# Four-tile products, the rest of x split once for four blocks, squares three blocks ahead, and loads whose outermost dimension is the field

**Trace summary.** How to read it: one execution, slowest core, us unless ns; L and a number is a source line. 1 busy time by engine, 2 the same in 40 slices (tenths; PEclk the granted TensorE clock), 3 DMA queues, 4 the chain that set the end, 5 groups by cost and what they waited for, 6 DMA issues and landing times.

```text
span 1177.8 us, 15148 instructions
## 1 busy us (share of the span) xinstructions
PE 1065.0 (90%) x3843; PEld 731.5 (62%) x3843; DVE 962.7 (82%) x853; ACT 748.0 (64%) x1671; POOL 963.4 (82%) x386
## 2 busy tenths in 40 slices
PE   6479989999898998999999898999998998999998
PEld 2246666666666666666666666666665676666665
DVE  2557898888888888888889789888879888889888
ACT  1255676576676676676576576667667667667664
POOL 1177988888988888988888888888888898898872
PEclk8779999999999999999999999999999999999999
DMA  4454565554554555555565455455455455455542
GB/s 128 124 147 128 150 152 136 145 152 133 142 149 136 138 153 135 140 150 134 139 154 147 129 149 146 134 147 150 131 143 152 131 147 148 131 145 154 132 76 47
DMA packets 87395, 162.08 MB, mean 138 GB/s; under 512 B 7880, under 2 KB 9192, under 8 KB 87208
## 3 DMA queue, kind: packets, MB, share of 16 engines
q1 hardware_dynamic: 86296, 161.02, 52.4%
q10 hardware_dynamic: 1040, 0.51, 0.2%
HBM read 93.96 MB, written 0.39 MB: 80 GB/s over the span
## 4 chain that ended last, share of the span: by engine, by line
POOL 48%; issue 17%; SPq 15%; DMA 14%; DVE 3%; POOLq 1%; PE 0%; ACT 0%; ACTq 0%; DVEq 0%
POOL sql L339 18%; POOL rot L323 11%; DMA x<-x_rows 11%; POOL al L352 10%; SPq L215 8%; POOL xz L334 5%; POOL xzs L346 4%; SPq L254 2%; SPq L223 2%; SPq L219 2%; DMA hid<-y0r 2%; DVE bl L544 1%; DVE za L529 1%; DMA za<-w_far 1%; DMA rot<-x_rows 1%
## 5 line engine op out<-in xcount | busy, mean ns | idle before, releaser
L438 ACT ACTIVATE bh<-zb 128x1024 fp32r<-128x1024 f32 x256 | 261.4, 1021 | 368.9 <-DVE zb L538 365.5
L529 DVE TENSOR_TENSOR za<-xb,hid 128x1024 f32<-128x1024 f32 x256 | 311.3, 1216 | 151.8 <-DMA hid<-y0r 151.8
L339 POOL TENSOR_TENSOR sql<-rot,sqh 128x2048 fp32r<-128x2048 f32 x61 | 279.6, 4584 | 104.0 <-ACT sqh L393 104.0
L538 DVE TENSOR_TENSOR zb<-xb,hid 128x1024 f32<-128x1024 f32 x256 | 315.5, 1232 | 14.5 <-DVE bl L544 2.2
L544 DVE TENSOR_TENSOR bl<-zb,bh 128x1024 fp32r<-128x1024 f32 x256 | 312.7, 1221 | 14.7 <-ACT bh L438 13.9
L323 POOL TENSOR_TENSOR rot<-x,rot 128x2048 f32<-128x2048 f32 x62 | 285.7, 4608 | 35.8 <-DMA x<-x_rows 35.3
L649 PE MATMUL y<-za,w1n 128*128 128x512 f32 x640 | 300.6, 600 | 0.0
L352 POOL TENSOR_TENSOR al<-za,ah 128x1024 fp32r<-128x1024 f32 (+1 forms) x128 | 236.2, 1845 | 29.4 <-ACT ah L431 20.3
L629 PE MATMUL y<-bh,w1h 128*128 128x512 f32 x512 | 228.6, 447 | 0.0
L629 PE MATMUL y<-bh,w1l 128*128 128x512 f32 x512 | 203.9, 398 | 0.0
L649 PEld LDWEIGHTS y<-za,w1n 128*128 128x128 f32 x640 | 124.0, 194 | 106.8 <-issue 91.9
(11 more groups left out here) (48 smaller groups left out, 1133.1 us busy)
## 6 DMA issues: line engine op xcount, KB each, us to landing
rot<-x_rows SPq DMA_DIRECT2D x256, 256.0 KB
hid<-y0r SPq DMA_DIRECT2D x256, 256.0 KB, 7.0
x<-x_rows SPq DMA_DIRECT2D x64, 256.0 KB
rot<-x_rows SPq DMA_DIRECT2D x128, 64.0 KB, 8.2
za<-w_tiles SPq DMA_DIRECT2D x1, 1024.0 KB, 8.6
za<-w_near ACTq DMA_DIRECT2D x1, 256.0 KB, 3.0
out<-sums SPq DMA_DIRECT2D x1, 256.0 KB, 2.0
za<-w_far ACTq DMA_DIRECT2D x1, 192.0 KB, 4.2
```

Of the source, the lines that this page charges most:

```text
L339: done(nc.gpsimd.tensor_tensor(sql[:, n % SQ_RING], rot[:, n % 2], sqh[:, n % SQ_RING], ALU.subtract), s_square_low, splits0_done(n, past))
L438: nc.scalar.activation(bh[:, unit(b, v) % B_RING], zb_of(b, v), ACT.Copy).then_inc(s_b_high, 1)
L529: nc.vector.tensor_tensor(za[:, u % Z_RING], fields, hid8[:, b % HID_RING, 0:2, :], ALU.mult).then_inc(s_a, 1)
L538: nc.vector.tensor_tensor(zb_of(b, v), fields, hid8[:, b % HID_RING, 2:4, :], ALU.mult).then_inc(s_b, 1)
```

**Old kernel.**

| what | us |
| --- | --- |
| time, median of 3 runs | 1179.16 (1177.87 to 1180.94) |
| the profiled execution: time / span | 1179.82 / 1177.8 |
| PE (TensorE matmul) busy | 1065.0 (90% of the span) |
| POOL (GpSimd) busy | 963.4 (82%) |
| DVE (VectorE) busy | 962.7 (82%) |
| ACT (ScalarE) busy | 748.0 (64%) |
| mean granted TensorE clock | 0.97 |
| DMA | 162.08 MB, 138 GB/s |

**Task.**

```python
# x: (512, 32, 64); w0: (128, 1024); w1: (128, 2048)
z = einsum('bhd,bfd->bhfd', hidden, x)        # all products of a hidden row and a field
y = relu(einsum('bcd,oc->bod', z, w) + b)     # layer 0: hidden = x; layer 1: hidden = y[:, :64]
out = concatenate([y0[:, 64:], y1], axis=1).sum(-1)
```

**Modification.** VectorE forms four tiles in one instruction (128x2048), for each of four groups v of fields; v = 0 and 2 go to PSUM (now one buffer of four banks), v = 1 and 3 to SBUF. Four tiles are now native and twelve split. The copies and low parts are in halves of two tiles. The sum of layer 1 is taken by ScalarE in the accumulator of its relu. `xz` and its split are made once for four blocks from an own load of x (`xq`, `xm`), and four DMAs lay the parts out as the matmul's operand (`xs`). Squares run three blocks ahead. In the loads of x, the field is the outermost dimension and the rotation the inner one, with layer 0's weight rows permuted on the host to match. Layer 0's hidden and direct output rows alternate, so the sums of layer 0 go over all 128 partitions, and the copies of hidden rows read every eighth partition.

```diff
-rows = bass.AP(x_rows.tensor, x_rows.offset, [[0, KK], [N, F], [1, N]])              # x4
+rows = bass.AP(x_rows.tensor, x_rows.offset, [[N, F], [0, KK], [1, N]])
-rows = bass.AP(x_rows.tensor, x_rows.offset + KK * j * N, [[N, KK], [N, F], [1, N]])  # rot
+rows = bass.AP(x_rows.tensor, x_rows.offset + KK * j * N, [[N, F], [N, KK], [1, N]])
...
+def load_xq(g, past):                       # sync, once for four blocks
+    if g >= 1:
+        sp.wait_ge(s_xql, GROUP * g + past)
+    for c in range(2):
+        cols = bass.ds((GROUP * g + 2 * c) * C + C * past, 2 * C)
+        rows = bass.AP(x_rows.tensor, x_rows.offset, [[N, F], [0, 2], [1, N]])
+        sp.dma_start(xq[2 * F * c:2 * F * (c + 1)], rows[:, :, cols]).then_inc(s_xq_in, 16)
+        sp.dma_start(xm[2 * F * c + 1:2 * F * (c + 1):2], x_rows[16:16 + F, cols]).then_inc(s_xq_in, 16)
+def copy_xs(g, past):
...
+    for c in range(2):
+        first = (GROUP * g + 2 * c) % XS_RING
+        for part, half in ((xqh, c), (xql, 1 - c)):
+            sp.dma_start(xs[2 * F * half:2 * F * (half + 1), first:first + 2].bitcast(F32),
+                         part[2 * F * c:2 * F * (c + 1)].bitcast(F32)).then_inc(s_xs_in[first // 2], 16)
...
-    copies = y0r[q * H:(q + 1) * H, :].unsqueeze(1).broadcast_to([H, G, C])
+    copies = y0r[4 * (q % 2) + 2 * (q // 2):P:G, :].unsqueeze(1).broadcast_to([H, G, C])
...
 def iteration(b, past):                     # sync
+    n, m = b + AHEAD, b + SQ_AHEAD          # AHEAD, SQ_AHEAD = 2, 3
+    if b % GROUP == 0 and 2 <= b // GROUP + 2 < GROUPS:
+        load_xq(b // GROUP + 2, past)
+    if b % GROUP == 0 and 1 <= b // GROUP + 1 < GROUPS:
+        copy_xs(b // GROUP + 1, past)
+    if 0 <= n <= LAST:
+        copy_y0(n, past)
+    if 2 <= m + 2 <= LAST and b >= -SQ_AHEAD:
+        load(m + 2, past)
...
 def iteration(b, past):                     # gpsimd
+    m = b + SQ_AHEAD
+    if b >= 1:
+        low_a(b - 1, 3, past)
+    if SQUARES_DVE <= m <= LAST:
+        square(m, past)
+    if b >= 0:
+        low_a(b, 1, past)
+    if b % GROUP == 2 and 1 <= b // GROUP + 2 < GROUPS:
+        rest(b // GROUP + 2, past)
+    if b % GROUP == 3 and 1 <= b // GROUP + 2 < GROUPS:
+        xq_low(b // GROUP + 2, past)
+    if NATIVE0 <= m <= LAST:
+        square_low(m, past)
...
+def sum1(b, i, past):                       # scalar; on vector before, one TENSOR_REDUCE
+    act.wait_ge(s_a_used, a_done(b, 3, past))
+    cols = slice(i * D, (i + 1) * D)
+    nc.scalar.activation(y1r[:, cols], y1_of(b)[:, cols], ACT.Relu, bias=bias1[:, :],
+                         accum_out=sums1[:, bass.ds(b * SB + i + SB * past, 1)]).then_inc(s_sum1, 1)
...
 def iteration(b, past):                     # scalar
+    n, m = b + AHEAD, b + SQ_AHEAD
+    if b >= 0:
+        high_b(b, 0, 0, past)
+        high_b(b, 0, 1, past)
+        high_a(b, 1, past)
+    if b >= 1:
+        for i in range(SB):
+            sum1(b - 1, i, past)
+    if NATIVE0 <= m <= LAST:
+        square_high(m, 0, past)
+        square_high(m, 1, past)
+    if b >= 0:
+        high_b(b, 2, 0, past)
+        high_b(b, 2, 1, past)
+        high_a(b, 3, past)
+    if b % GROUP == 2 and 1 <= b // GROUP + 2 < GROUPS:
+        xq_high(b // GROUP + 2, past)
+    if 0 <= n <= LAST:
+        relu0(n, past)
...
+        for i in range(SB):
+            sum0(n, i, past)
...
+def form(b, v, past):                       # vector
+    if v == 0:
+        dve.wait_ge(s_hid_in[b % 2], landed(4, b, past))
+    dve.wait_ge(s_xb, m_done(b, v, past))
+    if v % 2 and b >= 1:
+        dve.wait_ge(s_a_used, a_done(b - 1, v, past))
+    elif v % 2 == 0 and (b, v) != (0, 0):
+        dve.wait_ge(s_bl, halves_done(b, v - 2, 1, past))
+    to = za[:, v // 2] if v % 2 else zb[:, :]
+    fields = xb[:, v % 2].unsqueeze(1).broadcast_to([P, QUARTERS, C])
+    nc.vector.tensor_tensor(to, fields, hid8[:, b % 2], ALU.mult).then_inc(s_m, 1)
...
 def iteration(b, past):                     # vector
+    for v in (0, 2):
+        form(b, v, past)
+        form(b, v + 1, past)
+        low_b(b, v, 0, past)
+        low_b(b, v, 1, past)
...
 def iteration(b, past):                     # tensor
+    n = b + AHEAD
+    if b >= 0:
+        broadcast(b, 2, past)
+        high_terms(b, 0, past)
+        broadcast(b, 3, past)
+        whole(b, 1, past)
+        high_a(b, 1, past)
+        low_terms(b, 0, past)
+    if 0 <= n <= LAST:
+        layer0(n, past)
+    if b >= 0:
+        low_a(b, 1, past)
+    if 0 <= b + 1 <= LAST:
+        broadcast(b + 1, 0, past)
+    if b >= 0:
+        high_terms(b, 2, past)
+    if 0 <= b + 1 <= LAST:
+        broadcast(b + 1, 1, past)
+    if b >= 0:
+        whole(b, 3, past)
+        high_a(b, 3, past)
+        low_terms(b, 2, past)
+        low_a(b, 3, past)
```

More of the change, by code:

```diff
@@ L37 @@
 QUARTERS = HID // H
[L38 to L42, removed]
+GROUP = 4
+XS_RING = 2 * GROUP
+SPLIT_TILES = tuple((v, q) for v in (0, 2) for q in range(QUARTERS)) + tuple((v, q) for v in (1, 3) for q in (2, 3))
+WHOLE_TILES = tuple((v, q) for v in (1, 3) for q in (0, 1))
+AHEAD, SQ_AHEAD = 2, 3
 NATIVE0 = 3
@@ L74, in cin_kernel @@
     LAST = NB - 1
[L78 to L89, removed]
+    GROUPS = NB // GROUP
     ctx = ExitStack()
@@ L147, in cin_kernel @@
         s_first_rot_in = sem("s_first_rot_in")
-        s_rot16_in = [sem("s_rot16_in0"), sem("s_rot16_in1")]
-        s_hid_a_in = [sem("s_hid_a_in0"), sem("s_hid_a_in1")]
-        s_hid_b_in = [sem("s_hid_b_in0"), sem("s_hid_b_in1")]
+        s_hid_in = [sem("s_hid_in0"), sem("s_hid_in1")]
+        s_xq_in = sem("s_xq_in")
+        s_xs_in = [sem(f"s_xs_in{i}") for i in range(XS_RING // 2)]
         s_first_squares = sem("s_first_squares")
[L152 to L158, removed]
+        s_sq, s_sqh, s_sql = sem("s_sq"), sem("s_sqh"), sem("s_sql")
+        s_rest, s_xqh, s_xql = sem("s_rest"), sem("s_xqh"), sem("s_xql")
+        s_y0, s_relu0, s_sum0, s_sum1 = sem("s_y0"), sem("s_relu0"), sem("s_sum0"), sem("s_sum1")
+        s_xb, s_m = sem("s_xb"), sem("s_m")
+        s_bh, s_bl, s_b_used = sem("s_bh"), sem("s_bl"), sem("s_b_used")
+        s_ah, s_al, s_a_used = sem("s_ah"), sem("s_al"), sem("s_a_used")
         s_out = sem("s_out")
         def blocks(eng, iteration):
-            first = HEAD - AHEAD
-            trips = (NB - AHEAD - 2 - first) // BODY
-            for b in range(-AHEAD, first):
+            for b in range(-SQ_AHEAD, FIRST):
                 iteration(b, 0)
-            with eng.Fori(0, trips) as trip:
-                for b in range(first, first + BODY):
+            with eng.Fori(0, TRIPS) as trip:
+                for b in range(FIRST, FIRST + BODY):
                     iteration(b, trip * BODY)
-            for b in range(first + BODY * trips, NB):
+            for b in range(FIRST + BODY * TRIPS, NB):
                 iteration(b, 0)
-        def xb_of(b, v):
-            return xb[:, unit(b, v) % XB_RING]
         def y1_of(b):
@@ L193, in rot_landed, with xs_landed, sq_done, sqh_done @@
             return landed(4, n, past) - 32 * (n % 2 == 0)
[L195 to L201, removed]
+        def xs_landed(n, past):
+            return 32 * (n // XS_RING + 1) + 4 * past
+        def sq_done(m, past):
+            return m + 1 - SQUARES_DVE + past
+        def sqh_done(m, past):
+            return 2 * (m + 1 - NATIVE0) + 2 * past
+        def sql_done(m, past):
+            return m + 1 - NATIVE0 + past
+        def m_done(b, v, past):
+            return UNITS * b + v + 1 + UNITS * past
+        def halves_done(b, v, half, past):
+            return 4 * b + v + half + 1 + 4 * past
+        def b_done(b, v, past):
+            return 2 * b + v // 2 + 1 + 2 * past
+        def a_done(b, v, past):
+            return 2 * b + (v + 1) // 2 + 2 * past
         block = ctx.enter_context(nc.Block())
@@ L247, in copy_hidden, with cols_of, load_x4, load_rot @@
-            def copy_hidden(n, past):
+            def cols_of(n, past):
+                return bass.ds(n * C + C * past, C)
+            def load_x4(n, past):
+                rows = bass.AP(x_rows.tensor, x_rows.offset, [[N, F], [0, KK], [1, N]])
+                sp.dma_start(x4[:, n % 2, :], rows[:, :, cols_of(n, past)]).then_inc(s_x4_in[n % 2], 16)
+            def load_rot(n, j, past, s_in):
+                rows = bass.AP(x_rows.tensor, x_rows.offset + KK * j * N, [[N, F], [N, KK], [1, N]])
+                sp.dma_start(rot[:, n % 2, j, :], rows[:, :, cols_of(n, past)]).then_inc(s_in, 16)
@@ new lines, in load @@
+            def load(n, past):
+                if n >= 2:
+                    if n - 2 < NATIVE0:
+                        sp.wait_ge(s_y0, n - 1)
+                    else:
+                        sp.wait_ge(s_sql, sql_done(n - 2, past))
+                load_x4(n, past)
+                for j in range(4):
+                    load_rot(n, j, past, s_first_rot_in if n == 0 and j < 2 else s_rot_in[n % 2])
+            def load_xq(g, past):
[6 more added lines that the diff above has]
```

(185 more changed lines are left out.)

366 lines of the change are left out of this document (85 added, 281 removed).

**Outcome.** Faster: a run takes 9.9% less time than it did.

The changed kernel took 1062.13 us (median of 4 runs, 1061.54 to 1063.27), the kernel before 1178.76 us (median of 4 runs). The ratio is 0.9009, with a 95% interval of 0.8994 to 0.9025: 117 us faster.

What follows compares the result with a forecast made beforehand. SyncE's nearly full queue was taken to bound the kernel before; TensorE would set the pace after. Saving 17.4 - 16.1 = 1.3 us on each of 64 blocks, 83 us, gave 1179 - 83 = 1096 us, range 1050 to 1145.

Steps and rivals of the forecast that it cites:

- SyncE's queue, nearly full: Kernel before: issuing DMAs fills 17.1 us in one block of 17.4, with the copies of hidden rows last in the queue.
- The load of x would be issued in 1.1 us in place of 4.8: SyncE's queue: with the field outermost, this load is issued like its neighbours, in about 1.1 us in place of 4.8.
- VectorE's 2.4 us a block: VectorE's wait for the hidden rows, 2.4 us a block, goes because they are issued before the next loads.
- TensorE would set the pace at 16.0 to 16.2 us a block: Steady blocks of the changed kernel: TensorE becomes the limit with few gaps, at 16.0 to 16.2 us a block.
- a native tile turned into a split one: TensorE's work: this takes its busy time from 16.2 to about 15.9 us a block.
- 11 to 14 us a block: SyncE's queue after the change: 11 DMAs at 1.0 to 1.3 us each, so it no longer sets the pace.
- The order of work: Hidden rows issued before loads remove VectorE's 2.4 us a block; squares one block earlier remove TensorE's wait for low squares.
- The start and end: Outside the 64 blocks, 64 us before: longer chain, extra block of squares and four-block load give back nothing to 5 us.
- The strongest way to the other side: SyncE's queue stays full from waiting data and more bytes: 17.9 us a block, 1210 us; chance of slower 0.06.

**Why the prediction was right, and where its terms were off.**

The main cause is the shape of five loads. With the field as the outermost dimension (32) of the load of x and of the four rotations, and nothing else changed, the kernel before fell from 1179 to 1042.28 us. With the old shapes (outermost dimension 4) put back into the changed kernel alone, it rose from 1062 to 1391.06 us. In the kernel before, the load of x took a median of 2.4 us to be issued and up to 4.8; with the new shape it takes 0.6. SyncE issues all loads and all copies of hidden rows in one queue, so slow loads delayed the copies, and VectorE waited 55.2 us of the 400 between 500 and 900 us for them.

The page "DMA: Bandwidth & Descriptors" of the Trainium skill says in "Rules for kernel authors" that an outermost dimension of c < 16, such as a broadcast of c copies put first, keeps the whole DMA on at most c of the 16 DMA engines. By that rule 1.31 MB a block went through four engines. The traces agree, also in the number. Between 500 and 900 us exactly four DMA packets were under way for 41% of the time in the kernel before, moving 94 GB/s together, and at least four for 99%. With the new shapes alone there were exactly four for 0.7% of the time and none at all for 19%. The counts of packets under 512 B fit as well: 4 for a load in the old shape and 16 in the new. A load that was itself unchanged landed in 8.4 us beside the loads of 4, and in 3.2 us beside those of 32.

So what was full lay one step below the queue. An estimate from these numbers: if the loads of 1.31 MB go through four engines and the other 1.22 MB of a block through all 16, each of the four has 0.40 MB to move. In a block of 17.5 us that is 23 GB/s, and four packets alone moved 94 / 4 = 23.5 GB/s each. By this estimate the four engines had no time to spare, and issuing slowed down behind them.

Point by point:

- **What bounds the kernel before: SyncE's queue, nearly full. Right as to the place, and one step short of the cause.** The queue issued DMAs for 15.4 of the 17.5 us of a block, and what held it up were the transfers under way, as above. When ScalarE's relu ahead of the copies was moved forward by itself, the time stayed at 1179.14 us, and the chain that ended last then ran through the queue and the DMAs for 73% of the span.
- **The load of x would be issued in 1.1 us in place of 4.8, like its neighbours, and VectorE's 2.4 us a block would go. Right in outcome, under-sized in the first.** It takes 0.6 us, and VectorE's wait for the hidden rows is gone. But the neighbours were no measure: the rotations had an outermost dimension of 4 too. One took a median of 0.87 us and up to 4.4 in the kernel before, and takes 0.54 us now. The queue was forecast to issue for 11 to 14 us a block and does so for 7.2.
- **TensorE would set the pace at 16.0 to 16.2 us a block. The engine is right, the size is off.** It is 15.7 us. The busy time of 16.2 us a block before was taken for work, less 0.3 us for a native tile turned into a split one. But the same 60 matmul records a block are busy for 15.7 us, 400 us in 25.5 blocks, once the loads have the new shape and TensorE never waits; so the half microsecond was not work. It was waits that the modelled ends of matmuls cover, or the mean granted clock of 0.98 in place of 1.00; the two were not separated. The work is read from how closely matmuls follow each other: 53 at 0.23 us and four native tiles at 0.855 us make 15.6 us. A native tile turned into three matmuls of 0.23 us saves 0.17 us by this. At 64 blocks, 0.4 us is 26 us of the 34 us by which the prediction lay above the measured time.
- **The order of work (copies ahead of loads, squares three blocks ahead) would help to take the waits away. Wrong.** With the new shapes alone the steady blocks take 15.7 us, as they do with the whole change, and TensorE has no idle time between 500 and 900 us. With the whole change it is idle for 2 us of the 400, so the 0.17 us that the native tile saves do not show in the period. The wide products, the split for four blocks and the sum on ScalarE bring nothing to the steady blocks: what they take off VectorE and GpSimd is work that nobody waited for.
- **The start and end would give back nothing to 5 us. Right as a sum, and it hides a loss.** What is left outside 64 blocks was 1179 - 64 x 17.5 = 59 us and is 1062 - 64 x 15.7 = 57 us; each is known to some 3 us, since 0.05 us a block make 3 us. The prediction had 64 us there before, because it took 17.4 us for a block: 23 waits in 400 us are not 23 whole blocks, and the matmul records give 22.9. That 0.1 us is 6 us of saving that it did not count. With the 26 us above and the 2 us here it makes up the 34. With the new shapes alone, however, it is 1042 - 64 x 15.7 = 37 us. The first product of layer 1 starts at 42.0 us in the kernel before, at 23.5 us with the new shapes alone, and at 47.0 us in the changed kernel, whose start has a longer chain of loads, the split of x for four blocks with its copies, and a first relu that stands behind the second group's high part. With that relu moved ahead the first product started 3.5 us earlier and the kernel took 1058.45 us, 3.7 us less. The other 16 us were not taken apart; that the loads and the split cost them is not shown.
- **The strongest way to the other side: issuing is slow from data waiting in the DMA engines, not from the shape. Half of it holds.** Issuing does slow down when the data ahead does not drain: a load of x in the old shape is issued in 0.6 us at the least in the kernel before, and in a median of 0.68 us in the changed kernel with the old shapes, where it stands first behind the copies. But the shape decides how fast the data drains. The changed kernel moves 183 MB at 173 GB/s; with the old shapes it moves the same 183 MB at 131 GB/s.

Left open: why the changed kernel with the old shapes is so much slower than the kernel before, which has them too. It moves 183 / 162 = 1.13 times the bytes, at 131 in place of 138 GB/s, and exactly four packets are under way for 51% of the stretch in place of 41%. By the estimate above the four engines have 0.425 MB a block in place of 0.40, 5% more, but the block takes 20.9 us in place of 17.5, 19% more. Whether loads that now come later in the block cost the rest was not separated. The kernel before with the new shapes also takes other rows of x than it should for the rest of x; its instructions have the same sizes, and its time is read on that ground.

**What to carry to other kernels.**

When the issue time of one and the same DMA varies several times over (here 0.6 to 4.8 us) and a small unchanged load takes 8 us to land, look at the outermost dimension of the transfers beside it before touching the order of work. Put a large dimension outermost (here 32 in place of 4) and permute the weights instead. When a change has many parts, time the cheapest one alone: here two lines, with the weights permuted to match, held all of the gain, and the rest cost 20 us outside the steady blocks.

**What the runs showed that was not expected.**

- Loads of 64 KB are no cheap way out: cut into four in the kernel before, the loads of a block took 11.6 us of queue time (16 in 9.9 us and 4 in 1.7 us), against 3.3 us for the same bytes in five loads of the new shape. The kernel took 1208 us.
- The page's chain can name an engine that is not the cause. The kernel before showed GpSimd with 48% of it and SyncE's queue with 15%; with one relu moved and the time unchanged it showed the queue with 56% and GpSimd with 11%. It names who was waited for last, step by step, and neither share shows that the transfers under way were the limit.
- Four tiles in one VectorE instruction take 2300 ns, against 1232 + 1216 ns for two of two tiles: 0.15 us saved per product.
